# Second gather of a graph network: two pairs of a body scaled by ScalarE instead of one

### What does this kernel compute?

```python
z = einsum('ni,hio->nho', h, W)                       # 4 heads x 64
e = leaky_relu(e_src[src] + e_dst[dst], 0.01)
e_exp = exp(e - segment_max(e, dst)[dst])
alpha = e_exp / segment_sum(e_exp, dst)[dst]
msg = alpha[:, :, None] * z[src]
out = segment_sum(msg, dst).reshape(n, 256)
```

### Which lines change?

ScalarE scales the rows of groups 2 and 3 of each body, VectorE those of groups 0 and 1. Before, VectorE had 0, 1 and 2 and ScalarE group 3. ScalarE signals after each group, and the waits count accordingly.

```diff
+BYV = 2
 # GpSimd, before it fills a row buffer again
-                    pool.wait_ge(us_ready, (HALF - 1) * (n - 2))
-                    pool.wait_ge(act_scaled, n - 2)
+                    pool.wait_ge(us_ready, BYV * (n - 2))
+                    pool.wait_ge(act_scaled, (HALF - BYV) * (n - 2))
 # VectorE
-                    if g < HALF - 1:
+                    if g < BYV:
                         u0 = half * NS + g * SUB
                         nc.vector.tensor_tensor(US[:, u0:u0 + SUB, 0:D].rearrange("p s (h o) -> p s h o", h=GH),
...
 # ScalarE
-                for s in range(NS - SUB, NS):
-                    for h in range(GH):
-                        c = slice(h * GO, (h + 1) * GO)
-                        last = nc.scalar.activation(US[:, half * NS + s, c], ROWS2[b3][:, s, c], ACT.Copy, scale=US[:, half * NS + s, D + h:D + h + 1])
-                last.then_inc(act_scaled, 1)
+                for g in range(BYV, HALF):
+                    for s in range(g * SUB, (g + 1) * SUB):
+                        for h in range(GH):
+                            c = slice(h * GO, (h + 1) * GO)
+                            last = nc.scalar.activation(US[:, half * NS + s, c], ROWS2[b3][:, s, c], ACT.Copy, scale=US[:, half * NS + s, D + h:D + h + 1])
+                    last.then_inc(act_scaled, 1)
 # TensorE
-                    if g < HALF - 1:
-                        pe.wait_ge(us_ready, (HALF - 1) * n + g + 1)
+                    if g < BYV:
+                        pe.wait_ge(us_ready, BYV * n + g + 1)
                     else:
-                        pe.wait_ge(act_scaled, n + 1)
+                        pe.wait_ge(act_scaled, (HALF - BYV) * n + g - BYV + 1)
```

### Where does the old version spend its time?

How to read it: one execution, slowest core, us unless ns; L and a number is a source line. 1 busy time by engine, 2 the same in 40 slices (tenths; PEclk the granted TensorE clock), 3 DMA queues, 4 the chain that set the end, 5 groups by cost and what they waited for, 6 DMA issues and landing times.

```text
span 5431.1 us, 88609 instructions
## 1 busy us (share of the span) xinstructions
PE 3729.8 (69%) x19908; PEld 2910.0 (54%) x19909; DVE 3316.1 (61%) x10791; ACT 1045.5 (19%) x4274; POOL 3609.6 (66%) x3742
## 2 busy tenths in 40 slices
PE   5666666666666666779976666666666666666598
PEld 3555555555555555346655455554555555555356
DVE  5556555555656555773346666666666666666774
ACT  2210000000000000331132222222222222222132
POOL 4777777777777777113337777777777777777550
PEclk7777777777777777979986767777777777777798
DMA  5333333333333333100025555555555555555001
GB/s 161 104 104 104 103 104 104 103 104 104 104 103 104 104 104 104 22 16 0 0 67 154 153 153 152 153 153 153 152 153 152 153 153 153 150 155 137 13 0 47
DMA packets 227673, 585.48 MB, mean 108 GB/s; under 512 B 64755, under 2 KB 92901, under 8 KB 227470
## 3 DMA queue, kind: packets, MB, share of 16 engines
q0 software_dynamic: 161456, 444.68, 29.1%
q1 hardware_dynamic: 66014, 138.99, 7.9%
HBM read 563.17 MB, written 20.26 MB: 107 GB/s over the span
## 4 chain that ended last, share of the span: by engine, by line
POOL 34%; PE 27%; issue 22%; DVE 8%; DMA 4%; DVEq 2%; ACT 1%; POOLq 1%; SPq 0%; ACTq 0%
POOL G L618 17%; PE PB L1527 12%; POOL A L618 9%; POOL G L561 7%; DMA G<-hTab,IDX 4%; PE PB L1604 3%; PE PB L1617 3%; DVE A L752 2%; PE PB L1804 2%; PE PB L1729 2%; PE PB L1736 2%; DVEq L413 1%; PE PB L1530 1%; DVE A L762 1%; DVE S L750 1%
## 5 line engine op out<-in xcount | busy, mean ns | idle before, releaser
L561 POOL DMA_INDIRECT G<-hTab,IDX x1664 | 1593.9, 958 | 547.7 <-issue 437.6
L1527 PE MATMUL PB<-S,G 128*128 128x128 f32 x6656 | 1276.2, 353 | 771.2 <-DMA G<-hTab,IDX 310.9
L1527 PEld LDWEIGHTS PB<-S,G 128*128 128x128 f32 x6656 | 1118.9, 254 | 861.6 <-DVE A L762 446.4
L618 POOL DMA_INDIRECT G<-zTab,IDX x1112 | 1102.5, 991 | 406.2 <-issue 404.7
L762 DVE TENSOR_TENSOR A<-A,PB 128x384 f32 x832 | 457.6, 550 | 692.3 <-PE PB L1530 690.7
L1697 PE MATMUL PB<-A,w 128*128 128x260 f32 x1664 | 626.5, 513 | 347.1 <-DVE w L1092 340.2
L1697 PE MATMUL PB<-A,S 128*128 128x260 f32 x1664 | 704.8, 593 | 208.8 <-DVE A L1097 207.9
L750 DVE TENSOR_SCALAR S<-iota,DLS,WS 128x128 f32<-128x128 f32 x1664 | 586.6, 353 | 183.9 <-issue 98.6
L618 POOL DMA_INDIRECT A<-zTab,IDX x552 | 565.7, 1025 | 168.2 <-issue 167.6
L1697 PEld LDWEIGHTS PB<-A,S 128*128 128x128 f32 x1664 | 471.3, 299 | 332.3 <-issue 230.0
L1697 PEld LDWEIGHTS PB<-A,w 128*128 128x128 f32 x1664 | 398.6, 254 | 459.9 <-DVE w L1092 360.2
(11 more groups left out here) (328 smaller groups left out, 4179.7 us busy)
## 6 DMA issues: line engine op xcount, KB each, us to landing
A<-dlTab SPq DMA_DIRECT2D x208, 512.0 KB
G<-hTab,IDX POOLq DMA_INDIRECT x1664
G<-zTab,IDX POOLq DMA_INDIRECT x1112
A<-zTab,IDX POOLq DMA_INDIRECT x552
zTab<-G SPq DMA_DIRECT2D x49, 130.0 KB, 1.9
hTab<-G SPq DMA_DIRECT2D x49, 128.0 KB, 1.7
XH<-in_x_dram SPq DMA_DIRECT2D x3, 2048.0 KB, 16.1
out_dram<-XH SPq DMA_DIRECT2D x48, 128.0 KB
```

The lines of the kernel that those rows point to most:

```text
L561: pool.indirect_dma_start(GU[:, j * NU + s, :], None, hTab, bass.IndirectOffsetOnAxis(ap=IDXU[:, j * NU + s:j * NU + s + 1], axis=0)).then ...
L618: pool.indirect_dma_start(ROWS2[j % 3][:, s, :], None, zTab, bass.IndirectOffsetOnAxis(ap=IDX[:, j % 3, s:s + 1], axis=0)).then_inc(rows2_ ...
L1527: nc.tensor.matmul(PB[g][:, k * P:(k + 1) * P], GU[:, j * NU + g * SUB + b, k * P:(k + 1) * P], S[:, g, b, :], start=(b == 0), stop=(b == ...
```

### What were the times without the change?

| | |
|---|---|
| median of 3 runs | 5432.62 us (5426.26 to 5433.5) |
| profiled execution, its time | 5433.44 us |
| its span | 5431.1 us |
| PE / DVE / ACT / POOL busy | 69% / 61% / 19% / 66% |
| L618, the gather's indirect DMAs into G | 1112, mean 991 ns |
| L618, those into A | 552, mean 1025 ns |
| granted TensorE clock, whole span | 0.782 |

### What happened to the run time?

New time over old: 0.9929, so faster.

| | |
|---|---|
| before | 5430.85 us (median of 4 runs on the same chip) |
| after | 5392.07 us (5388.27 to 5394.94, 4 runs) |
| ratio | 0.9929, 95% interval 0.9912 to 0.9946 |
| granted TensorE clock, whole span, before / after | 0.782 / 0.778 |

The change made the kernel 39 us faster. The forecast was 5417 us with a range of 5398 to 5434.

A forecast was written before the change was run, and what follows sets the result against it. The prediction took GpSimd's gathers to bound the second gather. The moved work counted nothing, and the third multiply's collisions returned 15 us from 5432 us (nothing moves), giving 5417 us, range 5398 to 5434.

The forecast's parts named there:

- GpSimd is what bounds the stage: Second gather: 8 indirect DMAs a body at 1.31 us make 10.5 us a body, 208 bodies; everything else waits for GpSimd.
- The moved work itself is worth nothing on either engine: Per body, VectorE loses a 0.68 us multiply; ScalarE gains 2.0 us, fitting its 8.0 us idle; neither lies on the path.
- A collision of about 0.07 us a body: Second gather: removing the third multiply, which lengthens a gather it meets, returns 0.07 us of GpSimd a body, 15 us.
- The sum: Whole kernel: only the third multiply's 15 us side effect is left, as neither direct term lies on the path; 5417 us.
- a risk of 21 us: Slower rival: copy and one-hot compares behind the third multiply meet a gather's start, net 0.10 us a body, 5453 us; slower 0.09.

### Why was the prediction right about the way and wrong about the size?

**The cause of the outcome.** GpSimd's gathers set the pace of this stage. Alone a gather takes 0.95 us; what it takes over that is called its lengthening here. VectorE scales the rows of a group with one multiply of 0.68 us, three in a body before and two after, and a gather that starts within the first 0.55 us of one, which has both inputs in SBUF, is lengthened by what is left of these 0.55 us. The change took away a third of these multiplies, and the 1,664 gathers became 40.1 us shorter in sum (1668.2 to 1628.1 us) for a span that became 39.2 us shorter. About a third of it is the removed multiply's own collisions. Two thirds are collisions of the remaining VectorE instructions, which moved against the gathers because VectorE's body is 0.68 us shorter: with an instruction of 0.68 us that collides with no gather put in the third multiply's place, all but 12.9 us of the gain was gone.

**GpSimd is what bounds the stage: right.** In the kernels before and after and the nine variants run here, the span less the sum of these gathers lies between 3761.7 and 3768.1 us, while the spans run from 5376.8 to 5438.2.

**The moved work itself is worth nothing on either engine: right.** With ScalarE scaling two pairs and VectorE executing the third multiply all the same, as a scratch instruction, the kernel took 1.0003 (0.9994 to 1.0012) of the time before. ScalarE had room even for all four pairs: that kernel took 0.9896 (0.9881 to 0.9911) of it, and ScalarE still idled 2.0 us a body.

**A collision of about 0.07 us a body, 15 us in all, goes with the third multiply: right.** The prediction priced the gathers that meet the removed multiply, and nothing else. The trace of the kernel before has 12.6 us of lengthening at gathers that start during it, and 2.0 us more at three that start 0.13 us ahead of it and take 1.63 us. With a scratch instruction in its place that lasts as long but reads one input from PSUM, the kernel took 0.9978 (0.9968 to 0.9987) of the time before, 12.9 us less, and 192 gathers that started during the scratch instruction were lengthened by nothing. The Trainium skill (page "SBUF — State Buffer", section "Who interferes with whom") says that a VectorE instruction with two SBUF inputs contends with a GpSimd instruction that reads SBUF. These two runs agree: the same instruction cost 12.5 us with its second input in SBUF and nothing with it in PSUM.

**The sum stopped there: this is the step that failed.** The forecast was 15 us less than before, and 39 us came. The prediction held everything else in place, that is, it put the change in all other collisions at nothing. It considered that the instructions behind the third multiply would come 0.68 us earlier and might meet a gather, as a risk of 21 us, at a price that none of its rows gave; it did not ask where the other collisions were and what would move them. They were the larger part. Of the 92.4 us by which gathers were lengthened, 37.0 stood at the first multiplies of the bodies and 29.1 at the transposed compares (VectorE's 128x256 comparisons that make the transposed one-hots). After the change these were 18.8 and 22.8. That is 24.5 us, nearly all of the 25 us that the sum lacked. The transposed compares are among the instructions behind the third multiply that the prediction feared; they came earlier and cost 6.3 us less, not more. That the way was right rests on the third multiply's own term. That the rest helped and did not hurt was luck, as no step of the prediction speaks for it.

**It took one ordinary body for all of them.** In the body that the prediction read, the third multiply starts 0.48 us ahead of a gather and costs 0.07 us. The cost is about 0.55 us less that distance, so another place costs far more. VectorE's program is a loop of six bodies, and it falls behind by some 5 us at each turn. In the second body after each turn the first multiply began 0.03 us ahead of a gather, and such a gather took 1.46 us instead of 0.95. After the change it begins 0.55 us ahead, where the cost is zero. This one place had 15.0 us of lengthening before and 0.8 us after. That the position is worth time by itself was shown in the kernel before: with all three multiplies kept and a 0.41 us scratch instruction added in front of that one, which moves it and what follows it, the kernel took 0.9971 (0.9960 to 0.9981) of its time, 15.6 us less, and the place was down to 0.6 us.

**The gain is not what a shorter VectorE gives in general.** With one multiply left on VectorE the kernel took 0.9934 (0.9918 to 0.9949) of the time before, against 0.9929 with two. The second multiplies' 9.5 us were saved, and the first multiplies and all compares together cost 62.5 us instead of 43.8. The some 26 us that the change brought beyond the third multiply could not have been read off the rows that the prediction used, nor from the length of a body.

**What stays open.** Which bodies' length sets the position of that first multiply. With a scratch instruction of 0.68 us (one input in PSUM) added to the changed kernel in the third to fifth of six bodies it is back at 0.04 us, and the kernel took 0.9953 (0.9940 to 0.9967) of the time before; in the first two or in the sixth alone it stays away, and the kernel took 0.9932 (0.9919 to 0.9946) and 0.9929 (0.9915 to 0.9942). Four forecasts of where the instruction would cost time all missed, and the times are not fine enough to rule out that each body costs the same. The steps from a body's length to the position were not found. Nor was it found what makes the difference at the start of a gather: one that starts 0.12 to 0.13 us ahead of a multiply takes 1.02 us in some cases and 1.63 in others, and one that starts 0.06 us ahead or less is hardly lengthened.

### What carries over to other kernels?

Where GpSimd's indirect DMAs set the pace, list their durations, not their mean: each one over the shortest length (0.95 us here) points to a VectorE instruction that ran at its start or began within 0.13 us of it. Such an instruction costs by its position, so removing one changes what all the others cost; sum the lengthening over every instruction and every body of the loop, the ones after the loop's turn above all, and give the forecast a range of the size of that sum (92 us here, of which the change returned 40). If one operand can lie in PSUM, or the work on ScalarE, the instruction's own collisions are gone, as they were here; what a shorter body does to the others is not known before it is run.

### What did the runs show of the hardware?

- A gather's indirect DMA takes 0.95 us on GpSimd; started within the first 0.55 us of a 0.68 us multiply with both inputs in SBUF, it takes 0.95 us plus what is left of those 0.55 us, at most 1.49 us in any kernel here. Starting later in the multiply it is not lengthened.
- A gather that starts 0.12 to 0.13 us ahead of such a multiply can be lengthened by the whole of it: four gathers of the kernel before took 1.62 to 1.63 us, others at that distance 1.02 us. In the kernel whose third multiply reads one input from PSUM, and in the one without multiplies on VectorE, no gather took over 1.49 us.
- The multiply of the same length with one input in PSUM (0.68 us) lengthens no gather: 192 gathers, -0.3 us in all. Nor do the additions that read one input from PSUM (0.42 us): 182 gathers of the kernel before start during one, -0.2 us in all.
- The compares with a single SBUF input, which write 128x256 in bf16 (0.35 us), do hold gathers up that start 0.05 to 0.2 us after them, by up to 0.27 us: 29.1 us in all before and 32.9 us in the kernel that has no multiplies left on VectorE.
- VectorE idles for some 5 us at each turn of its loop of six bodies (4.99 us in one turn of the kernel before) while it waits for nothing that the profile shows. It is off the path here: the gathers go on with 0.30 us between two, and VectorE catches up in the next two bodies.
